# GpSimd takes the scale's multiply and floor of each block quantisation, and the variance's multiply-add, in a two-layer transformer kernel

## The edit

VectorE now makes only the largest magnitude and its reciprocal. GpSimd multiplies and floors both: the reciprocal (into `q_inv`, with the constant that keeps ties down) and the scale (into `q_scale`), one after the other. The multiply-add of the variance (`ln_ve`) goes from VectorE to GpSimd, ahead of the power. The last two weight pieces are quantised over their 704 columns and no longer over 768. The orders of TensorE, ScalarE, VectorE, GpSimd and SyncE are new throughout, with 88 filler products for 94.

```diff
-        def quant_scale(link, w, src, floor):
+        def quant_largest(link, w, src):
             n = src.shape[-1] // BLK
             v = nc.vector
-            link(v.tensor_reduce(q_inv[w][:, 0:n], blocks(src), AX_X, ALU.max, apply_absolute_value=True))
-            link(v.tensor_scalar(q_neg[w][:, 0:n, 0], q_inv[w][:, 0:n], -1.0 / (6.0 * TIE_DOWN), -floor / TIE_DOWN, ALU.mult,
-                                 ALU.min))
-            return v.reciprocal(q_inv[w][:, 0:n], q_neg[w][:, 0:n, 0])
-
-        def quant_divide(eng, w, xn):
+            link(v.tensor_reduce(q_scale[w][:, 0:n], blocks(src), AX_X, ALU.max, apply_absolute_value=True))
+            return v.reciprocal(q_neg[w][:, 0:n, 0], q_scale[w][:, 0:n])
+
+        def quant_divide(eng, link, w, xn, floor):
             n = xn.shape[-1] // BLK
-            eng.tensor_scalar(q_scale[w][:, 0:n], q_neg[w][:, 0:n, 0], -TIE_DOWN, None, ALU.mult)
+            link(eng.tensor_scalar(q_inv[w][:, 0:n], q_neg[w][:, 0:n, 0], -6.0 * TIE_DOWN, -TIE_DOWN / floor, ALU.mult,
+                                   ALU.max))
+            eng.tensor_scalar(q_scale[w][:, 0:n], q_scale[w][:, 0:n], 1.0 / 6.0, floor, ALU.mult, ALU.max)
             return eng.tensor_tensor(blocks(xn), blocks(xn), per_block(q_inv[w], n), ALU.mult)
...
                 elif kind in ("ln", "lnF") and step[3] == 0:
                     w, t = int(kind == "lnF"), step[2]
                     pool.wait_ge(*at("momentsF" if w else "moments", step))
+                    scale, shift = (1 + EPS, EPS * EPS) if kind == "ln" and att(i)[0] == 0 else (1.0, EPS)
+                    pc.link(pool.tensor_scalar(ln_ve[w][:, t:t + 1], ln_mv[w][:, t, 1:2], scale, shift, ALU.mult, ALU.add))
                     pool.tensor_tensor(ln_rs[w][:, t:t + 1], ln_ve[w][:, t:t + 1], neg_half[:, :], ALU.pow)\
...
-            def moments(w, t, src, twice):
+            def moments(w, t, src):
 
                 ch.link(dve.bn_stats(ln_st[w][:, t, :], src[:, t, :]))
-                ch.link(dve.bn_aggr(ln_mv[w][:, t, :], ln_st[w][:, t, :]))
-                scale, shift = (1 + EPS, EPS * EPS) if twice else (1.0, EPS)
-                return dve.tensor_scalar(ln_ve[w][:, t:t + 1], ln_mv[w][:, t, 1:2], scale, shift, ALU.mult, ALU.add)
+                return dve.bn_aggr(ln_mv[w][:, t, :], ln_st[w][:, t, :])
```

`link` makes an engine wait until the write of its own instruction has landed. A part of VectorE's list before and after, where the last weight pieces and the first quantised activations stand:

```diff
-max.1.1.1 max.1.1.2 max.1.1.3 wq.3.0 max.1.2.0 out.0.1 max.1.2.1 max.1.2.2 max.1.2.3 out.0.2 max.1.3.0 wq.3.3 wq.4.0
-max.1.3.1 out.0.3 max.1.3.2 lnF.1.0.0 lnF.1.1.0 wq.4.3 lnF.1.0.1 xq.1.0.0 max.1.3.3 xq.1.0.2 lnF.1.1.1 out.1.0
-xq.1.1.0 tpF.1.0 wq.5.0 xq.1.1.2 u.1.0 out.1.1 u.1.1 wq.5.3 hq.1.0.0 hq.1.1.0 tpF.1.1 out.1.2 hq.1.0.2 hq.1.1.2
+max.1.1.1 max.1.1.2 max.1.1.3 out.0.1 wq.3.0 max.1.2.0 max.1.2.1 max.1.2.2 out.0.2 wq.3.3 out.0.3 max.1.2.3
+lnF.1.1.0 lnF.1.0.0 wq.4.0 max.1.3.0 max.1.3.1 max.1.3.2 lnF.1.0.1 lnF.1.1.1 xq.1.0.0 xq.1.1.0 max.1.3.3 xq.1.0.2
+out.1.0 wq.5.0 tpF.1.0 xq.1.1.2 wq.4.3 u.1.0 out.1.1 u.1.1 tpF.1.1 hq.1.0.0 hq.1.1.0 wq.5.3 hq.1.0.2 out.1.2
```

More of the change, by code:

```diff
@@ L132 @@
     "PE": """
[L133 to L157, removed]
+warm.13@0 tp.0.0@6 tp.0.1@2 warm.13@0 qk.0.0@6 qk.0.1@7 v.0@4 warm.10@0 max.0.0.0@5 max.0.0.1@2 tp.1.0@6 tp.1.1@5
@@ new lines @@
+wt.0.0@1 wt.0.1@7 warm.1@0 negmax.0.0@4 max.0.1.0@6 max.0.1.1@2 warm.6@0 negmax.0.1@2 max.0.2.0@1 exp.0.0.0@6
+max.0.2.1@4 exp.0.0.1@0 qk.1.0@3 wt.1.0@4 negmax.0.2@2 max.0.3.0@5 max.0.3.1@6 qk.1.1@3 pv.0.0.0@6 pv.0.0.1
+negmax.0.3@2 wt.1.1@5 out.0.0@6 max.1.0.0@0 max.1.0.1@2 exp.0.1.0@6 max.1.0.2@0 max.1.0.3@4 exp.0.1.1@2 exp.0.2.0@6
+exp.0.2.1@3 negmax.1.0@0 max.1.1.0@4 pv.0.1.0@1 pv.0.1.1 max.1.1.1@6 max.1.1.2@0 max.1.1.3@2 wt.2.0@7 out.0.1@6
+exp.0.3.0@4 exp.0.3.1@0 wt.2.1@7 negmax.1.1@1 max.1.2.0@2 max.1.2.1@4 max.1.2.2@6 pv.0.2.0@0 pv.0.2.1 exp.1.0.0@1
@@ new lines @@
+out.0.2@5 max.1.2.3@3 pv.0.3.0@7 pv.0.3.1 exp.1.0.1@5 out.0.3@7 exp.1.0.2@1 v.1@0 exp.1.0.3@3 wt.3.0@1 negmax.1.2@4
+max.1.3.0@5 wt.3.1@7 max.1.3.1@2 max.1.3.2@0 pv.1.0.0@4 pv.1.0.1 pv.1.0.2 pv.1.0.3 exp.1.1.0@6 max.1.3.3@4 out.1.0@3
+exp.1.1.1@0 exp.1.1.2@6 exp.1.1.3@2 pv.1.1.0@0 pv.1.1.1 pv.1.1.2 tpF.1.0@7 exp.1.2.0@4 exp.1.2.1@2 negmax.1.3@1
+pv.1.1.3 u.1.0@6 u.1.1@1 out.1.1@5 tpF.1.1@0 exp.1.2.2@3 warm.1@6 exp.1.2.3@1 exp.1.3.0@6 pv.1.2.0@2 pv.1.2.1
+pv.1.2.2 pv.1.2.3 exp.1.3.1@4 out.1.2@0 exp.1.3.2@1 wt.4.0@3 exp.1.3.3@4 wt.4.1@6 pv.1.3.0@7 u.1.2@1 wt.5.0@5
@@ new lines @@
+pv.1.3.1 pv.1.3.2 pv.1.3.3 warm.2@4 out.1.3@3 warm.5@4 u.1.3@1 hT.1.0@4 warm.6@6 dn.1.0@0 wt.5.1@6 hT.1.1@4
+warm.12@5 tpF.2.0@2 dn.1.1 hT.1.2@1 u.2.0@4 u.2.1@2 dn.1.2@1 hT.1.3@6 warm.2@7 tpF.2.1@3 tp.2.0@0 dn.1.3 u.2.2@2
+u.2.3@5 tp.2.1@4 warm.1@7 hT.2.0@0 qk.2.0@3 qk.2.1@4 dn.2.0@7 hT.2.1@5 v.2@6 dn.2.1 warm.2@1 max.2.0.0@3 hT.2.2@0
+max.2.0.1@1 warm.2@5 dn.2.2@6 hT.2.3@3 negmax.2.0@5 max.2.1.0@0 dn.2.3 max.2.1.1@1 tp.3.0@0 exp.2.0.0@3 exp.2.0.1@5
+negmax.2.1@1 tp.3.1@7 max.2.2.0@2 max.2.2.1@4 qk.3.0@1 negmax.2.2@3 exp.2.1.0@6 max.2.3.0@4 qk.3.1@0 max.2.3.1@1
@@ new lines @@
+exp.2.1.1@5 pv.2.0.0@3 pv.2.0.1 exp.2.2.0@1 negmax.2.3@6 out.2.0@3 max.3.0.0@4 max.3.0.1@6 pv.2.1.0@3 pv.2.1.1
+exp.2.2.1@0 negmax.3.0@7 out.2.1@6 max.3.1.0@4 max.3.1.1@0 exp.2.3.0@6 pv.2.2.0@4 pv.2.2.1 exp.2.3.1@2 out.2.2@1
+negmax.3.1@0 max.3.2.0@4 max.3.2.1@6 pv.2.3.0@1 pv.2.3.1 exp.3.0.0@4 exp.3.0.1@6 negmax.3.2@2 max.3.3.0@0 out.2.3@3
+max.3.3.1@4 v.3@6 exp.3.1.0@4 tpO.2.0@2 tpO.2.1@7 pv.3.0.1@3 pv.3.0.2 pv.3.0.3 wo.2.0@2 wo.2.1@1 negmax.3.3@4
+exp.3.1.1@6 exp.3.2.0@1 exp.3.2.1@4 out.3.0@7 tpF.3.1@1 pv.3.1.1@0 pv.3.1.2 pv.3.1.3 exp.3.3.0@5 tpF.3.0@0 out.3.1@2
@@ L158 @@
+exp.3.3.1@3 pv.3.2.1@6 pv.3.2.2 pv.3.2.3 c.3.0@1 out.3.2@0 c.3.1@7 pv.3.3.1@3 pv.3.3.2 pv.3.3.3 c.3.2@6 out.3.3@1
+c.3.3@2 tpO.3.0@7 tpO.3.1@3 dc.3.0@0 dc.3.1 wo.3.0@4 wo.3.1@7 c.3.4@2 c.3.5@6 dc.3.2 dc.3.3 warm.5@5 tpF.4.1@7
+tpF.4.0@1 dc.3.4 dc.3.5 c.4.0@7 c.4.1@4 c.4.2@2 warm.4@5 c.4.3@0 c.4.4@6 dc.4.0@5 c.4.5@1 dc.4.1 dc.4.2 dc.4.3
+warm.2@3 dc.4.4 warm.1@3 dc.4.5
 """,
     "ACT": """
-w0.0 w0.1 tp.0.0 tp.0.1 qk.0.0 qk.0.1 wq.0.2 qpad.1.0 kpad.1.0 v.0 tp.1.0 tp.1.1 negmax.0.0 wt.0.0 wt.0.1 qk.1.0
@@ L161 @@
[L161 to L170, removed]
@@ L171 @@
-c.3.0 c.3.1 h1.3.0 pv.3.3.3 h1.3.1 c.3.2 tpO.3.0 tpO.3.1 c.3.3 h1.3.2 h1.3.3 c.3.4 c.3.5 h1.3.4 h1.3.5 tpF.4.1
-tpF.4.0 c.4.0 c.4.1 h1.4.0 c.4.2 h1.4.1 h1.4.2 c.4.3 c.4.4 h1.4.3 c.4.5 h1.4.4 h1.4.5
+w0.0 w0.1 tp.0.0 tp.0.1 qk.0.0 qk.0.1 wq.0.2 v.0 kpad.1.0 kpad.1.1 tp.1.0 wt.0.0 negmax.0.0 wt.0.1 wq.1.2 tp.1.1
+wload.2 negmax.0.1 exp.0.0.0 qpad.1.0 qk.1.0 exp.0.0.1 qpad.1.1 wt.1.0 negmax.0.2 qk.1.1 pv.0.0.1 bload.0 negmax.0.3
+wt.1.1 exp.0.1.0 wq.2.2 exp.0.1.1 exp.0.2.0 wload.3 negmax.1.0 exp.0.2.1 pv.0.1.1 bsplit.0 bload.1 wt.2.0 exp.0.3.0
@@ new lines @@
+wt.2.1 exp.0.3.1 negmax.1.1 pv.0.2.1 wq.3.2 wload.4 exp.1.0.0 pv.0.3.1 bsplit.1 exp.1.0.1 exp.1.0.2 v.1 exp.1.0.3
+negmax.1.2 wt.3.0 wt.3.1 wload.5 pv.1.0.3 exp.1.1.0 exp.1.1.1 exp.1.1.2 exp.1.1.3 wq.4.2 tpF.1.0 exp.1.2.0 exp.1.2.1
+negmax.1.3 pv.1.1.3 wq.5.2 u.1.0 u.1.1 tpF.1.1 exp.1.2.2 exp.1.2.3 biases.0 exp.1.3.0 pv.1.2.3 exp.1.3.1 exp.1.3.2
+exp.1.3.3 wt.4.0 wt.4.1 wt.5.0 pv.1.3.3 u.1.2 hT.1.0 wt.5.1 u.1.3 hT.1.1 tpF.2.0 hT.1.2 u.2.0 u.2.1 hT.1.3 tpF.2.1
+tp.2.0 u.2.2 tp.2.1 hT.2.0 u.2.3 qk.2.0 qk.2.1 hT.2.1 hT.2.2 hT.2.3 negmax.2.0 tp.3.0 exp.2.0.0 exp.2.0.1 tp.3.1
@@ new lines @@
+negmax.2.1 negmax.2.2 qk.3.0 exp.2.1.0 qk.3.1 exp.2.1.1 pv.2.0.1 negmax.2.3 exp.2.2.0 pv.2.1.1 exp.2.2.1 negmax.3.0
+exp.2.3.0 pv.2.2.1 exp.2.3.1 negmax.3.1 pv.2.3.1 exp.3.0.0 exp.3.0.1 negmax.3.2 tpO.2.0 tpO.2.1 exp.3.1.0 pv.3.0.3
+negmax.3.3 exp.3.1.1 exp.3.2.0 exp.3.2.1 pv.3.1.3 tpF.3.1 exp.3.3.0 tpF.3.0 exp.3.3.1 pv.3.2.3 c.3.0 c.3.1 h1.3.0
+pv.3.3.3 h1.3.1 c.3.2 tpO.3.0 tpO.3.1 c.3.3 h1.3.2 h1.3.3 c.3.4 c.3.5 h1.3.4 h1.3.5 tpF.4.1 tpF.4.0 c.4.0 c.4.1
+h1.4.0 c.4.2 h1.4.1 h1.4.2 c.4.3 c.4.4 h1.4.3 c.4.5 h1.4.4 h1.4.5
@@ L180 @@
-xq.1.1.0 tpF.1.0 wq.5.0 xq.1.1.2 u.1.0 out.1.1 u.1.1 wq.5.3 hq.1.0.0 hq.1.1.0 tpF.1.1 out.1.2 hq.1.0.2 hq.1.1.2
[L181 to L189, removed]
+kpad.0.0 kpad.0.1 ln.0.0.0 ln.0.1.0 vpad.0 ln.0.0.1 ln.0.1.1 w0.0 tp.0.0 tp.0.1 w0.1 tp.0.0 tp.0.1 wq.0.0 ln.1.1.0
@@ new lines @@
+ln.1.0.0 qk.0.0 wq.1.0 qk.0.1 wq.0.3 ln.1.1.1 ln.1.0.1 max.0.0.0 max.0.0.1 max.0.1.0 max.0.1.1 wq.1.3 max.0.2.0
+max.0.2.1 qk.1.0 max.0.3.0 max.0.3.1 wq.2.0 qk.1.1 out.0.0 max.1.0.0 max.1.0.1 max.1.0.2 max.1.0.3 wq.2.3 max.1.1.0
+max.1.1.1 max.1.1.2 max.1.1.3 out.0.1 wq.3.0 max.1.2.0 max.1.2.1 max.1.2.2 out.0.2 wq.3.3 out.0.3 max.1.2.3
+lnF.1.1.0 lnF.1.0.0 wq.4.0 max.1.3.0 max.1.3.1 max.1.3.2 lnF.1.0.1 lnF.1.1.1 xq.1.0.0 xq.1.1.0 max.1.3.3 xq.1.0.2
+out.1.0 wq.5.0 tpF.1.0 xq.1.1.2 wq.4.3 u.1.0 out.1.1 u.1.1 tpF.1.1 hq.1.0.0 hq.1.1.0 wq.5.3 hq.1.0.2 out.1.2
```

64 lines of the change are left out of this document (37 added, 27 removed).

## The program it belongs to

```python
def _layernorm(x, axis=-1, eps=1e-05):
    m = jnp.mean(x, axis=axis, keepdims=True)
    v = jnp.var(x, axis=axis, keepdims=True)
    return (x - m) / jnp.sqrt(v + eps)

def fp4_quant_dequant(x):                      # BLOCK = 16
    xb = x.reshape(shape[:-1] + (shape[-1] // BLOCK, BLOCK))
    scale = jnp.max(jnp.abs(xb), axis=-1, keepdims=True) / 6.0
    scale = jnp.maximum(scale, jnp.float32(1e-12))
    xn = xb / scale
    idx = jnp.searchsorted(_MID, jnp.abs(xn))
    q = _GRID[idx] * jnp.sign(xn) * scale
    return q.reshape(shape)

x = x + attn0(_layernorm(x)); x = x + ffn_fp4(_layernorm(x))
x = x + attn1_window(_layernorm(x)); x = x + ffn_int(_layernorm(x))
```

## Baseline

| what | value |
|---|---|
| time before, median of 3 runs | 197.26 us (197.1 to 197.55) |
| the profiled execution: its own time; span of its slowest core | 197.48 us; 195.4 us |
| busy: TensorE, VectorE, ScalarE, GpSimd | 181.8, 162.2, 103.5, 99.7 us |
| TensorE's filler products (line 757, 94 of them) | 26.1 us |
| the chain that ended last | TensorE 64%, VectorE 27%, issue 5%, ScalarE 1%, GpSimd 1% |
| VectorE and GpSimd busy, 20 to 40 us | 18.22 and 16.84 of 20 us |
| the same, 40 to 60 us | 18.91 and 16.32 of 20 us |
| the same, 60 to 80 us | 19.00 and 16.11 of 20 us |
| the same, 80 to 95 us | 14.21 and 11.08 of 15 us |
| the same, 145 to 165 us | 11.52 and 1.99 of 20 us |
| granted clock of TensorE | 0.997 to 1.0 on all cores |

### One profiled run, no edit

How to read it: one execution, slowest core, us unless ns; L and a number is a source line. 1 busy time by engine, 2 the same in 40 slices (tenths; PEclk the granted TensorE clock), 3 DMA queues, 4 the chain that set the end, 5 groups by cost and what they waited for, 6 DMA issues and landing times.

```text
span 195.4 us, 4306 instructions; the slowest of 8 cores (194.8 to 195.4 us)
## 1 busy us (share of the span) xinstructions
PE 181.8 (93%) x1524; PEld 145.3 (74%) x1524; DVE 162.2 (83%) x341; ACT 103.5 (53%) x198; POOL 99.7 (51%) x142
## 2 busy tenths in 40 slices
...
GB/s 146 265 19 158 165 67 207 197 76 140 78 1 0 77 1 3 243 79 0 5 2 0 54 3 184 139 4 1 81 133 116 6 1 95 70 5 0 54 0 54
DMA packets 11860, 14.30 MB, mean 73 GB/s; under 512 B 1280, under 2 KB 10688, under 8 KB 11840
## 3 DMA queue, kind: packets, MB, share of 16 engines
...
## 4 chain that ended last, share of the span: by engine, by line
PE 64%; DVE 27%; issue 5%; ACT 1%; POOL 1%; DVEq 0%; ACTq 0%
PE ps L757 7%; DVE negm L1270 6%; PE ps L946 6%; PE ps L793 6%; PE ps L991 5%; PE ps L975 4%; PE ps L899 4%; PE ps L874 4%; PE ps L808 3%; PE ps L826 3%; PE ps L834 3%; DVE work L558 3%; PE ps L870 3%; PE ps L829 3%; DVE q_neg L547 2%
## 5 line engine op out<-in xcount | busy, mean ns | idle before, releaser
L1270 DVE TENSOR_REDUCE negm<-ps 128x4 f32<-128x768 f32 (+4 forms) x40 | 38.9, 1001 | 1.7 <-PE ps L839 0.9
L1082 ACT ACTIVATE work<-ps 128x1024 f32<-128x1024 f32 (+3 forms) x40 | 32.0, 827 | 10.4 <-PE ps L874 7.3
L681 POOL TENSOR_TENSOR ln_rs<-ln_ve,neg_half 128x1 f32<-128x1 f32 x16 | 10.3, 644 | 46.7 <-DVE ln_ve L1176 46.6
L757 PE MATMUL ps<-identb 128*128 128x512 bf16 x94 | 26.1, 407 | 2.2 <-POOLq L636 2.2
L568 POOL TENSOR_TENSOR work<-work,q_scale 128x768 f32<-128x768 f32 (+4 forms) x18 | 17.7, 986 | 18.1 <-DVE work L559 17.5
L1014 ACT ACTIVATE work<-ps 128x256 f32<-128x256 f32 (+3 forms) x38 | 16.3, 435 | 9.9 <-PE ps L899 6.3
L554 POOL TENSOR_TENSOR work<-work,q_inv 128x768 f32<-128x768 f32 (+4 forms) x18 | 17.5, 970 | 0.0
L757 PEld LDWEIGHTS ps<-identb 128*128 128x128 bf16 x94 | 9.1, 103 | 11.2 <-issue 2.2
L899 PE MATMUL ps<-work 128*32 128x256 f32 (+3 forms) x352 | 17.4, 321 | 0.0
L826 PE MATMUL ps<-rows 127*128 127x128 f32 (+3 forms) x64 | 15.7, 355 | 1.0 <-DVE negm L1270 0.7
L865 PE MATMUL ps<-rows 128*128 128x256 f32 (+1 forms) x96 | 15.9, 296 | 0.1
...
## 6 DMA issues: line engine op xcount, KB each, us to landing
...
```

Source lines behind the costliest of these rows:

```text
L757: pe.matmul(ps[:, bank, :], identb[:, :], repeated(identb, 4), start=True, stop=True, skip_group_check=True)
L1082: act.activation(dst, head_columns(s, n, heads)[:, :, skip:n], ACT.Exp, scale=HD ** -0.5)\
L1270: dve.tensor_reduce(dst, src, AX_X, ALU.max, negate=True).then_inc(sems["max_done"], 1)
```

## A guess before measuring

VectorE was taken to bound the kernel from 20 to 95 us, TensorE behind 125 us. The sum: 197.26 - 4.6 (scale off VectorE) + 1.4 (quantisations) + 0.4 (norms) = 194.5 us, range 191.2 to 197.6 us.

## On the chip

The edit cost 2.9% of the run time.

| kernel | median | ratio to the kernel before, 95% |
|---|---|---|
| before | 197.35 us, timed beside the kernel after | 1 |
| after | 203.21 us | 1.029 [1.0267, 1.0314] |

The kernel became 2.9% slower. In some executions part of the cores were granted only about 0.85 of TensorE's clock: the medians are of all executions, the ratios leave such ones out, and a kernel that had no other is read by its remaining cores.

The account below looks back on a forecast made before the run.

Parts of the forecast that it names:

- Where the bound lies: From 20 to 95 us: VectorE bounds the kernel, busy 94% with GpSimd at 80%; behind 125 us TensorE sets the end.
- The gain on VectorE: On the chain that ended last the scale's instruction stands four times on VectorE; removing it gains 4.58 us.
- The wait that was to vanish: VectorE's scale instructions, up to 2.00 us for a few dozen columns, mostly wait; off VectorE that wait goes too.
- The price on GpSimd: One more small GpSimd instruction in each of four quantisations on the path costs 4 x 0.34 = 1.4 us.
- The norms: Layer norms at start and end: variance on GpSimd costs at least 0.1 us more each, 0.4 us for three or four.
- Orders and columns: The 704 columns for 768 in the weight pieces and the new instruction orders were counted as nothing.
- The rival: GpSimd takes some 5 us more between 20 and 80 us, TensorE waits: about 199.5 us; slower given 0.16.

## Looking back

### Why the prediction was wrong

**The main cause.** The change put 34 small instructions on GpSimd, 18 for the quantisations and 16 for the norms, most of them in the stretch from 20 to 125 us, where GpSimd goes from 74% to 82% busy; they cost more there than their removal from VectorE brought. Each side was measured by itself, in the orders of before: with the 34 left out on VectorE and not made anywhere, the kernel took 192.52 us, a gain of 4.75 us; with 34 like them added on GpSimd and VectorE left as it was, it took 205.25 us, a loss of 7.98 us. Moved from the one to the other they made 202.63 us, and with the new orders 203.21 us against 197.35 us before. That the new orders by themselves would have lost nothing is not shown (below).

**Where the bound lies** (said: VectorE bounds 20 to 95 us, 94% busy, with GpSimd at 80%). Right for the kernel before: once VectorE was relieved, TensorE had 81% of the chain and the kernel was 2.3% faster. But the step took the 20% that GpSimd was idle for room. Of the 14.7 us that it was idle from 20 to 95 us before, 8.5 us were waits inside a quantisation: 3.1 us ahead of its small instruction, for VectorE's reciprocal, and 5.4 us ahead of the scaling, for VectorE's rounding. After the change GpSimd was busy 14.37 us of the 15 us from 80 to 95 us, for 11.08 before, and VectorE waited for it 9.2 us in all (3.9 for the division, 3.4 for the norm's power, 1.9 for two other steps), for 0.9 us before.

**The gain on VectorE** (said: 4.58 us, from the four times that the scale's instruction stood on the chain). Right in size, with the 34 instructions left out and made nowhere: 4.75 us, though that run also has the 704 columns for 768 in two weight pieces. Between the first feed-forward product and attention part 2 it gains 2.9 us, where two of the four instructions stood with 2.85 us. Ahead of that it gains 0.8 us where the other two stood with 1.73 us, and behind it 1.0 us where nothing had been counted, so part of the agreement is luck.

**The wait that was to vanish** (said: the scale's instruction takes up to 2.00 us for a few dozen columns because it waits for something, and that wait goes with it). The first half is right: the median of the 18 is 0.20 us. In the kernel before, the timeline has, first on GpSimd and then on VectorE (start us, us, engine line op):

```profile
78.23 0.90 POOL L739 TENSOR_TENSOR work<-work 128x320 f32<-128x320 f32 x1
79.07 1.51 POOL L568 TENSOR_TENSOR work<-work,q_scale 128x768 f32<-128x768 f32 x1
...
81.31 0.83 POOL L554 TENSOR_TENSOR work<-work,q_inv 128x384 f32<-128x384 f32 x1
...
78.64 1.99 DVE L547 TENSOR_SCALAR q_neg<-q_inv 128x24 f32<-128x24 f32 x1
...
81.34 0.83 DVE L547 TENSOR_SCALAR q_neg<-q_inv 128x20 f32<-128x20 f32 x1
```

VectorE's two end at 80.63 and 82.17 us, GpSimd's at 80.58 and 82.14: VectorE's instruction was held until GpSimd's was done, the first of them over the rest of one GpSimd instruction and the whole of the next. The Trainium skill's page "SBUF — State Buffer", section "SBUF: two separate sides", calls the port pair that the two engines share an exclusive lock, where the loser blocks fully; the trace agrees, with 1.99 us for 24 columns. The second half holds only where GpSimd gets nothing in return, where VectorE's busy time fell by 10.0 us for 10.5 taken away. In the change it fell by 4.5 us: other instructions of VectorE now run into GpSimd's. The norm's normalising multiply, which nobody had touched, rose from 524 to 712 ns and the integer step of the activations' rounding from 464 to 644 ns, together 5.3 us over 28 instructions. Here a wait that came from the other engine's work did not leave with the instruction that showed it; it moved to others.

**The price on GpSimd** (said: 1.4 us for one more small instruction in each of the four quantisations on the path, and 0.4 us for three or four norms, 1.8 us in all). This is the step that failed. The measured price is 7.98 us with 34 such instructions added on GpSimd and VectorE left as it was, and 10.1 us where VectorE has been relieved. It was sized by the path of the kernel before, on which GpSimd hardly stood. But all 34 instructions stand in GpSimd's one list, ahead of work that others wait for, and each comes with a wait for its own write: from the first small instruction to the division a quantisation took 0.21 to 0.34 us before and 0.60 to 1.17 us after, and a norm got 0.28 us more where nothing ran beside it. GpSimd's busy time rose by 13.3 us, from 99.7 to 113.0, and the path followed it: its share of the chain went from 1% to 18%. The later start of each division does not explain it: with both pieces moved, in the orders of before, and the second small instruction put behind the division, so that the division starts earlier, the kernel took 205.15 us for 202.63, and cores at full clock still had spans of 201.2 us for 199.5 to 200.4.

**The norms.** They were given 0.4 us. With the variance alone moved the kernel took 200.39 us, 3.1 us more; with the quantisation's scale alone 199.2 us, 1.9 us more. The piece that looked smaller is the dearer one. With it alone VectorE waited 2.3 us for the norms' powers, for 0.6 us before; the rest of the 3.1 us was not traced to single waits.

**Orders and columns** (counted as nothing). On top of the new placement this held for the orders: it took 202.63 us with the orders of before, and 203.21 us with the new ones. By themselves the new orders do not look like nothing: with them and the placement of before, four cores at 0.98 of the clock had spans of 200.4 to 200.9 us, for 195.4 us before and 199.6 to 201.0 us after the change, and on one of them the clock accounts for an estimated 2.2 of the 5.0 us. So each of the two looks like a loss by itself, the two together lose little more than the placement alone, and what the placement costs in the new orders at full clock was not measured. With the new placement the new orders start the first projection 1.6 us later than the old ones (13.4 us for 11.8 us), mostly for a memset of VectorE among the first norms; they are 0.9 us ahead at the first feed-forward product (71.8 us for 72.7), and 0.5 us behind again at attention part 2 (118.9 us for 118.4). What the 704 columns are worth by themselves was not measured.

**The rival** (said: GpSimd takes some 5 us more between 20 and 80 us, falls behind, TensorE waits, 199.5 us; 0.16 for slower). This is what happened in kind, and larger: 203.21 us. TensorE waited 6.3 us for norms (1.2 before) and 3.1 us for quantised activations (0.3 before); a wait for the weight pieces does not show among its waits. GpSimd was busy 9.2 us more from 20 to 125 us, but not where the rival put it: 49.6 us from 20 to 80 us for 49.3 before, 3.3 us more from 80 to 95 and 5.6 us more from 95 to 125, where the work also arrived later. The Trainium skill's page "Perfetto Trace Analysis", section "Optimizing Scalar/DVE Operations", warns that moving operations between GpSimd and VectorE might not help, for the port that they share; the trace agrees, with 203.21 us for 197.35.

What stays open: how the 7.98 us divides between the time of the added instructions themselves and the port that they and VectorE's instructions hold against each other. No run here separates the two.
